# Score matmuls issued one step earlier, maxima behind the transposed copy, and recurrence units moved out of the attention's last steps

## The edit

Three things are changed. TensorE issues the scores of step k + 2 (not k + 1) in step k, and two steps of scores ahead of the loop. VectorE copies the transposes of step k - 1 ahead of the maxima of step k + 1, not behind them. The tables of slots put the 32 units at 2 in the last steps of a chain (steps 46 and 47), 15 in the expert stage and 15 in steps 0 to 14 of the next chain; before it was 8 (six of them in the drain), 15 and 9. The slots behind the last unit, which only accumulate, now share steps 15 and 16, and the tail of the recurrence begins two steps later.

```diff
-EARLY = {-1: 45, 0: 46, 1: 47, 2: 48, 3: 49, 4: 50, 5: 51, 6: 52, 7: 53}
+EARLY = {-1: 45, 0: 46, 1: 47}
 MOE_SLOT = len(EARLY) - 1
 MOE_END = MOE_SLOT + 15
-CHAIN_SLOTS = dict(zip(range(MOE_END, LAST_SLOT + 1), (0, 1, 2, 4, 5, 6, 8, 9, 10, 11, 12, 13, 14, 15)))
-TAIL = dict(gate=15, out=(16, 17), add=18, stats=19, var=20, seed=21, newton=22, norm=(23, 24), turn=25, copy=26)
+CHAIN_SLOTS = dict(zip(range(MOE_END, LAST_SLOT + 1), (0, 1, 2, 3, 4, 5, 6, 7, 8, 9, 10, 11, 12, 13, 14, 15, 15, 16, 16, 16)))
+TAIL = dict(gate=17, out=(18, 18), add=20, stats=20, var=20, seed=21, newton=22, norm=(23, 24), turn=25, copy=26)
...
-        def slot_at(k, kind):
...
+        def slots_at(k, kind):
+            return [i for i, at_k in CHAIN_SLOTS.items() if kind in (BODY, NO_PRE) and at_k == k]
...
-                for k in range(NS - 1):
+                for k in range(NS):
                     scores(k)
...
-                    if k + NS - 1 < steps:
-                        scores(k + NS - 1)
-                    i = slot_at(k, kind)
-                    if i is not None:
+                    if k + NS < steps:
+                        scores(k + NS)
+                    for i in slots_at(k, kind):
                         slot(g + 1, i)
...
                     done = due(k, ADD, chain)
                     if done is not None:
                         residual(done)
+                    if 0 < k <= steps:
+                        copy_prob_T(k - 1)
+                    if done is not None:
+                        residual_stats(done)
                     if k + 1 < steps:
                         maxima(k + 1)
-                    if done is not None:
-                        residual_stats(done)
-                    if 0 < k <= steps:
-                        copy_prob_T(k - 1)
                     if done is not None:
                         variance(done)
```

More of the change, by code:

```diff
@@ L1433, in attention @@
                         mask(i, 0)
-                    n = slot_at(k, kind)
-                    if n is not None:
+                    for n in slots_at(k, kind):
                         slot(g + 1, n)
```

## The program it belongs to

```python
# the recurrence: per token t, 256 channels x 16 states
dA = jnp.exp(dt_t[..., None] * A)
dBx = dt_t[..., None] * B_t[:, None, :] * x_t[..., None]
h = dA * h + dBx
y = jnp.einsum('bdn,bn->bd', h, C_t)
...
# each of the three attentions: 16 heads of 8
attn = jax.nn.softmax(jnp.einsum('bqhd,bkhd->bhqk', Q, K) * SCALE, axis=-1)
O = jnp.einsum('bhqk,bkhd->bqhd', attn, V).reshape(B, xN, DIM)
...
# order of the layers
x = _layernorm(x + mamba(x)); x = _layernorm(x + cross0(x, ctx)); x = _layernorm(x + experts(x))
x = _layernorm(x + self1(x)); x = _layernorm(x + cross1(x, ctx)); x = _layernorm(x + ffn(x))
```

## Where the time went without the edit

| | before |
|---|---|
| time, median of 3 | 1303.45 us (1289.81 to 1308.15) |
| the profiled execution | 1293.55 us, its span 1291.8 us |
| granted TensorE clock, mean | 0.835 |
| TensorE busy | 923.0 us (71%) |
| VectorE busy | 737.6 us (57%) |
| ScalarE busy | 528.8 us (41%) |
| GpSimd busy | 377.1 us (29%) |
| the chain that ended last, by engine | PE 54%, DVE 25%, issue 15% |

### Its profile

The page is one execution under the profiler, slowest core; times in us unless marked ns, Lnnn a source line. Parts: engine busy times, 40 slices in busy tenths (PEclk is TensorE's granted clock), DMA queues, the critical chain, the costliest instruction groups (busy, mean ns, idle before and its releaser), DMA issues.

```text
span 1291.8 us, 15619 instructions
## 1 busy us (share of the span) xinstructions
PE 923.0 (71%) x4480; PEld 490.1 (38%) x4480; DVE 737.6 (57%) x1670; ACT 528.8 (41%) x2170; POOL 377.1 (29%) x270
## 2 busy tenths in 40 slices
PE   5766668788667766788767766878766776776664
PEld 1223334444433433434433333534433334533332
DVE  2982379976443457977453448987453334723343
ACT  4322453364454442345435443335444342244342
POOL 2653115553211203654211112745221110331210
PEclk9897989899996777989898587979976675877596
DMA  5430002210001002210001001221000000000000
GB/s 200 130 99 0 35 17 98 87 44 2 5 1 34 1 9 92 82 58 17 1 5 34 1 1 54 85 68 39 1 5 1 1 1 9 1 1 1 1 1 9
DMA packets 21383, 42.86 MB, mean 33 GB/s; under 512 B 2544, under 2 KB 2928, under 8 KB 21168
## 3 DMA queue, kind: packets, MB, share of 16 engines
q1 hardware_dynamic: 21296, 41.83, 10.1%
HBM read 40.64 MB, written 1.18 MB: 32 GB/s over the span
## 4 chain that ended last, share of the span: by engine, by line
PE 54%; DVE 25%; issue 15%; POOL 2%; ACT 2%; DMA 1%; DVEq 1%; POOLq 0%; SPq 0%; ACTq 0%
PE ps L586 15%; PE ps L597 10%; DVE prob_T L1208 9%; PE ps L610 5%; DVE ps L1127 3%; DVE h L1135 3%; PE ps L401 2%; POOL hc L1415 2%; PE ps L695 2%; PE ps L551 2%; PE ps L626 2%; PE ps L548 2%; DVE res_main L1342 1%; PE ps L522 1%; PE ps L477 1%
## 5 line engine op out<-in xcount | busy, mean ns | idle before, releaser
L1200 DVE TENSOR_REDUCE n_max<-ps 128x4 f32<-128x480 f32 (+1 forms) x192 | 128.3, 668 | 457.9 <-PE ps L586 457.9
L905 ACT ACTIVATE prob<-ps,n_max 128x120 f32<-128x120 f32 (+1 forms) x768 | 268.7, 363 | 281.2 <-DVE n_max L1200 281.1
L1426 POOL TENSOR_TENSOR k_exp<-k_T,const_w 128x960 f32<-128x960 f32 (+1 forms) x92 | 168.2, 1843 | 510.8 <-ACT k_T L878 278.5
L597 PE MATMUL ps<-const_w,prob 128*120 128x128 f32 (+1 forms) x768 | 141.5, 315 | 245.8 <-DVE prob_T L1208 235.1
L597 PEld LDWEIGHTS ps<-const_w,prob 128*120 128x120 f32 (+1 forms) x768 | 94.2, 157 | 419.6 <-issue 401.5
L1415 POOL TENSOR_TENSOR hc<-h,c_s 128x512 f32<-128x512 f32 x128 | 162.5, 1270 | 282.8 <-DVE h L1135 282.8
L586 PE MATMUL ps<-k_exp,q_T 128*128 128x480 f32 (+1 forms) x384 | 238.7, 709 | 6.9 <-DVE k_exp L1194 4.4
L905 ACT ACTIVATION_READ_ACCUMULATOR prob<-ps,n_max 128x1 f32 x768 | 156.6, 204 | 0.0
L1135 DVE TENSOR_TENSOR_SCAN h<-d_a,ps 128x512 f32<-128x512 f32 x128 | 155.4, 1214 | 2.0
L477 PE MATMUL ps<-hc,const_w 128*128 128x512 f32 x256 | 141.9, 640 | 0.3 <-POOL hc L1415 0.3
L1208 DVE COPY prob_T<-ps 120x512 f32<-120x512 f32 (+1 forms) x192 | 130.4, 679 | 2.0 <-PE ps L597 2.0
(11 more groups left out here) (149 smaller groups left out, 1087.1 us busy)
## 6 DMA issues: line engine op xcount, KB each, us to landing
c_s<-c_rows SPq DMA_DIRECT2D x128, 256.0 KB, 3.2
rest_w<-rest_w_dram SPq DMA_DIRECT2D x1, 2888.0 KB, 11.6
x_pad<-x_pad_dram SPq DMA_DIRECT2D x4, 262.0 KB, 3.2
x<-x_tok_dram SPq DMA_DIRECT2D x4, 256.0 KB, 3.2
out_dram<-x SPq DMA_DIRECT2D x4, 256.0 KB, 2.7
mamba_w<-mamba_w_dram SPq DMA_DIRECT2D x1, 818.0 KB, 4.6
u<-conv_rep_dram SPq DMA_DIRECT2D x1, 512.0 KB, 5.4
ctx_T<-ctx_T_dram SPq DMA_DIRECT2D x4, 120.0 KB, 2.5
```

Of the source, the lines that this page charges most:

```text
L597: mm = nc.tensor.transpose(tiles(PT)[0:keys, h_, :], prob[k % NP][:, h_, 0:keys], ident)
L905: ex = nc.scalar.activation(prob[k % NP][:, h_, 0:keys], S[k % NS][:, h_ * keys:(h_ + 1) * keys], ACT.Exp, bias=n_max[k % NP][:, h_:h_ + 1 ...
L1200: nc.vector.tensor_reduce(n_max[k % NP][:, :], sc, AX.X, ALU.max, negate=True).then_inc(at[a, "m"], 1)
L1426: nc.gpsimd.tensor_tensor(*masked_k(s, half, 2, ATTN[a]["keys"]), ALU.mult).then_inc(at[a, "km"], 1)
```

## Forecast, written ahead of the run

The prediction took a loop closing once per attention step as the bound. Gains of 66 + 8 + 20 + 12 = 106 us, less 20 us for clock, left 86 us: 1217 us, range 1150 to 1275.

## Measured

Change in run time: -19.6%.

The changed kernel takes 1045.51 us, median of 4 runs (1041.91 to 1049.95), against 1300.9 us before on the same chip; the ratio is 0.8044 with a 95% interval of 0.7977 to 0.8112. Some executions of a kernel are over 1.5% longer than its fastest, at a lower granted clock; the ratios leave them out and the medians do not, so a ratio can differ from the quotient of two medians.

What follows compares the result with a forecast made beforehand.

Steps and rivals of the forecast that it cites:

- the loop that was to be broken: Attention steps: transposes, scores, maxima, copy, next transposes, once round per step; TensorE idle 245.8 us over 192 steps; both orders break it.
- Half of the idle: About half of TensorE's idle in attention steps filled: 66 us in three body chains, 8 in the first, 20 in the last.
- a loop over the exponentials: Attention steps after the change: a new loop taking two steps to go round; TensorE waits for exponentials, projections and value products fill.
- Less clock for a denser TensorE: A denser TensorE is granted less clock, as at 0.69 in one stretch before; 20 us taken off the gain.
- Where the units stand: Six units leave each drain, about 8 us gained; steps 0 to 15 some 3 to 5 us longer; net 12 us in three periods.
- The way to a slower kernel: Clock falls in all stages, TensorE the only bound, units cost more in steps than in the drain: 1320 us; slower 0.08.

## Afterwards

### Why the prediction was wrong

**What came out.** The forecast was 1217 us (1150 to 1275), a gain of 86 us; measured were 1045.5 us, a gain of 255. The direction and the place were right, and so was the loop that was to be broken. Two steps failed: the share of TensorE's wait that would go was put far too low, and the clock was taken off where it had to be added.

**The main cause** is a loop that went round once per attention step: transposes on TensorE, next scores behind them, VectorE's maxima, VectorE's copy of the transposes behind the maxima, next transposes. TensorE stood idle 245.8 us in it, 1.28 us in each of 192 steps, and after the change 9.0 us. With the two orders alone the kernel took 1049.0 us. With the tables of slots alone it took 1287.2 us, which is no difference clear of noise (ratio 1.0024, interval 0.9955 to 1.0092), and TensorE still waited 228.8 us ahead of its transposes.

**Half of the idle: mis-sized, the largest term.** The forecast was that about half of TensorE's wait would go, worth 66 us in the later steps of the body chains, 8 in the first chain and 20 in the last. Measured in the traces were 160.3, 3.9 and 51.0 us. In the later steps of the body chains the time in which TensorE did nothing fell from 143.8 to 32.9 us: over three quarters of it went, 111 us, and not half. In the last chain it was 43.4 us and is 12.9. The forecast named what could fill the wait, projections and value products, and a loop over the exponentials that would be left; TensorE's wait ahead of the scores, most of it for exponentials, is now 53.6 us in all. But the share was guessed, where a bound could be had: in a stretch at full clock TensorE was busy 53.6 of 80 us, so with the wait gone the stretch could shrink towards 54 us. In the first chain 8.5 us of idle went, about as forecast.

**Less clock for a denser TensorE: the wrong sign in the sum.** The forecast took off 20 us, because one stretch of the kernel before was at 0.69 of the clock and more work in less time was expected to bring more of that. The rows did not bear this out: that stretch was busy 58.7 of 80 us, while steps 0 to 15 of the same chain, busy 53.3 of 64 us, had 0.93, and a stretch busy 53.6 of 80 us had 0.99. They showed no order by load in either direction. After the change the mean rose from 0.835 to 0.878 and the later steps of the second body chain from 0.83 to 0.95, and the same 4480 matmuls were busy 848.9 us instead of 923.0. In the later steps of the body chains they were busy 50 us less. How much of these 50 us is clock, and how much is matmuls that follow each other more closely, was not tried.

What a higher clock is worth was tried in one stage. With one unused matmul put into TensorE's wait in each step of the last chain of the kernel before, that chain's clock rose from 0.75 to 0.96 and its 133.3 us fell to 113.2. So of the 51.0 us that this chain gained by the change, about 20 can be had by clock alone and 31 belong to the loop at equal clock, each read from one trace. In the first chain the clock did go down: in three traces with both old orders it had 0.92, 0.86 and 0.86, in four with one or both new orders 0.82, 0.86, 0.79 and 0.82, and its busy time grew by 4.5 us while 8.5 us of idle went. So there a denser TensorE was not given more.

The Trainium skill, in Perfetto Trace Analysis, under Matmul Optimizations, says that "the matmul engine dynamically scales power based on utilization, so it's important that matmuls execute back-to-back in batches". By that rule a kernel that waits less is granted more clock. The last chain with the filled wait (0.75 to 0.96) and the later steps of the body chains agree; the first chain (0.92 to 0.82) does not. TensorE: Matmul & The Clock Gate, another page of the Trainium skill, tells under A second HAM failure mode of short idles between groups of matmuls, in a bf16 kernel that cycles through PSUM banks, with a clock that goes back and forth between its two levels. The last chain of the kernel before looks like it in float32: idles of about 1.4 us a step, and a mean of 0.75, with stretches at 1.2 GHz (0.50, 24 us long) and at 2.4 GHz (1.00, 30 us long).

**Where the units stand: of no weight.** The tables moved the recurrence's units out of the drains. The forecast was 8 us gained in each of three drains and 3 to 5 us lost in each set of first steps, 12 us net. The drains gained 5.5, 6.8 and 5.5 us. A drain without units still takes 15.4 us, in which TensorE is busy 8.1, VectorE 7.3 and ScalarE 3.6 us. The first steps gained 5.0, 5.0 and 3.2 us under the new orders in spite of six more units each; with the new orders and the old tables they were 7.5 us shorter still, all three together, and other stages 9.3 us. In that trace the three drains were 14.3 us longer, so nothing measurable is left for the tables.

**The way to a slower kernel** that was named, TensorE as the only bound at a falling clock, did not come about: the mean clock rose. The unit that now stands between the exponentials and the transposes did no visible harm: the steps that hold one are faster than before.

**Which order did it.** Neither alone was needed. With TensorE's order put back the kernel took 1065.8 us, with VectorE's put back 1031.5 us, both against 1297.3 us before. The forecast treated the two as one change, which was enough for the sum, and so did not see that TensorE's new order alone could come out fastest, 14 us below both together.

### What to carry to other kernels

Where engines run in order, write down the loop that closes within one step, with every "comes behind" in a queue as an edge like a wait: here four short operations on two engines, of which no one was a bound, set the pace of 192 steps. Breaking one edge by changing the place of one call is enough. Try each edge alone before taking both: here, with the new tables each time, TensorE's new order alone took 1031.5 us, VectorE's alone 1065.8 and both together 1045.5. Why both are slower than the one was not isolated; the traces fit with a copy that has to wait (122.9 us in all) being put ahead of maxima that could have run. Bound what a stretch can gain by the engine's busy time in it. And allow for the clock in both directions: in the last chain idle of 1.4 us in each step went with a clock of 0.75 and the filled wait with 0.96, but the same loop also ran for 80 us at 0.99, and the first chain was granted less after the change.

### What was not expected of the hardware

A matmul whose result nobody reads made a stage faster. In the last chain of the kernel before, at 67% busy (89.58 of 133 us), the mean granted clock was 0.75; with 0.81 us of unused work a step in the wait it was 0.96, and the chain was 20.1 us shorter, while the body chains, left as they were, kept their clock. In the same chain without any fill the last eight steps ran at 1.00 while busy 15.04 of only 27 us, so the busy share of a stretch does not by itself tell the level that it gets. What tips it one way or the other in a given stretch stays open.
